# Both halves of a top-k on 32 partitions, an earlier turn of x3, and 40 dense passes whose result is unread

**Trace summary.** How to read it: one execution, slowest core, us unless ns; L and a number is a source line. 1 busy time by engine, 2 the same in 40 slices (tenths; PEclk the granted TensorE clock), 3 DMA queues, 4 the chain that set the end, 5 groups by cost and what they waited for, 6 DMA issues and landing times. The chain is left out here.

```text
span 700.3 us, 11491 instructions
## 1 busy us (share of the span) xinstructions
PE 581.5 (83%) x4384; PEld 545.7 (78%) x4384; DVE 380.1 (54%) x892; ACT 240.2 (34%) x454; POOL 171.3 (24%) x174
## 2 busy tenths in 40 slices
PE   5999999678899996988798869699207999999992
PEld 5989797547799986988697858578107999999992
DVE  3244243334453565337368873479983666666661
ACT  4541303006433534774385232243002222222220
POOL 0240504004310011002000100234107555546242
PEclk9999999879656997999798755899756999999997
DMA  9625223238102202020302000280002888777741
GB/s 305 189 51 153 74 73 84 62 104 150 43 1 51 52 2 56 10 52 2 64 2 51 1 13 1 72 197 25 24 0 57 203 223 217 200 200 191 209 116 13
DMA packets 38279, 62.92 MB, mean 90 GB/s; under 512 B 13812, under 2 KB 27828, under 8 KB 38228
## 3 DMA queue, kind: packets, MB, share of 16 engines
q1 hardware_dynamic: 33624, 58.71, 31.6%
q0 software_dynamic: 4608, 3.55, 3.3%
HBM read 51.62 MB, written 10.62 MB: 89 GB/s over the span
## 5 line engine op out<-in xcount | busy, mean ns | idle before, releaser
L1238 PE MATMUL bank<-xgm,wgm 128*128 128x144 f32 x384 | 82.5, 297 | 0.8 <-ACT xgm L1317 0.5
L1239 PE MATMUL bank<-xgr,wgr 128*128 128x144 f32 x384 | 80.1, 291 | 0.0
L938 POOL TENSOR_TENSOR pr<-pr,ri 72x288 f32<-72x288 f32 x32 | 21.2, 662 | 214.7 <-DVE ri L980 214.7
L1238 PEld LDWEIGHTS bank<-xgm,wgm 128*128 128x128 f32 x384 | 61.1, 195 | 3.3 <-issue 1.0
L1239 PEld LDWEIGHTS bank<-xgr,wgr 128*128 128x128 f32 x384 | 61.6, 195 | 0.0
L1322 ACT ACTIVATE sl<-bank 128x288 f32<-128x288 f32 x48 | 19.7, 411 | 111.6 <-PE bank L1239 111.6
L1388 POOL DMA_INDIRECT out<-ys,idx x32 | 50.3, 1573 | 12.2 <-POOL pspare L1385 7.3
L737 PE MATMUL bank<-pt,vm 72*128 72x72 f32 x256 | 47.8, 322 | 6.0 <-DVE os L987 5.7
L737 PEld LDWEIGHTS bank<-pt,vm 72*128 72x128 f32 x256 | 45.5, 247 | 7.1 <-ACT pt L882 6.4
L411 PE MATMUL bank<-xh,w1h 128*128 128x288 f32 x144 | 44.0, 305 | 7.7 <-DVE w1l L528 7.7
L1255 PE MATMUL bank<-wdh,ah 128*72 128x192 f32 x192 | 49.8, 259 | 0.7 <-DVE al L1450 0.7
(11 more groups left out here) (195 smaller groups left out, 1670.3 us busy)
## 6 DMA issues: line engine op xcount, KB each, us to landing
wgm<-in_Wgu SPq DMA_DIRECT2D x16, 768.0 KB, 5.6
wd<-in_Wd SPq DMA_DIRECT2D x16, 576.0 KB, 8.1
v_scratch<-vtok SPq DMA_DIRECT2D x12, 576.0 KB, 3.6
wgr<-in_Wgu SPq DMA_DIRECT2D x16, 384.0 KB, 7.2
vm<-v_scratch SPq DMA_DIRECT2D x8, 576.0 KB
xraw<-in_xT SPq DMA_DIRECT2D x3, 864.0 KB, 7.4
vtok<-in_W SPq DMA_DIRECT2D x6, 384.0 KB, 6.2
x3Tm<-in_Wqp SPq DMA_DIRECT2D x6, 384.0 KB, 3.3
```

The costliest lines, as they stand in the source:

```text
L938: pool.tensor_tensor(pr[:, n % 4, :, :], pr[:, n % 4, :, :], ri[:, n % 4, :].unsqueeze(2).broadcast_to([PAIR, BP, PAIR]), ALU.mult).then_i ...
L1238: pe.matmul(o, wgm[u][:, f:f + 128], xgm[u][:, :], start=True, stop=False)
L1239: ins = pe.matmul(o, wgr[u][:, f:f + 128], xgr[u][:, :], start=False, stop=True)
```

**Old kernel.**

| what | value |
|---|---|
| time, median of 3 runs | 704.23 us (704.1 to 704.82) |
| profiled execution | 702.06 us, span 700.3 us |
| TensorE busy | 581.5 us (83%), mean granted clock 0.873 |
| VectorE busy | 380.1 us (54%) |
| ScalarE busy | 240.2 us (34%) |
| two instructions of a product of 288 columns at the start of the last block | 0.96 us |
| activation table load | 1.28 us |

**Task.**

```python
h = relu(relu(patches @ W1 + b1) @ W2 + b2)
h = h + attention(layernorm(h)) @ W_proj + b_proj   # over the 8 heads of one token position group
x = layernorm(h)                                    # "x3" in the kernel
scores = sigmoid(x @ gate_weight.T)                 # N x 16
topk_score, topk_ids = lax.top_k(scores.T, 144)     # 16 experts, 144 tokens each
xg = x[topk_ids]
y = zeros.at[topk_ids].add((silu(xg @ Wg) * (xg @ Wu)) @ Wd * topk_score)
out = h + y + (silu(x @ Ws_g) * (x @ Ws_u)) @ Ws_d
```

**Change tried.** The gate weights stand in the second 16 columns of a wider tile, so that four products put the logits of the first half on 16 partitions and those of the second half on the next 16, in one bank; one Pick then runs on 32 partitions, and the merge is done after the turn. The 33 steps leave the last attention group. x3 of groups 0, 1 and 2 is turned among the q and k tiles two groups later (group 2's at the end) into bank 0. TensorE gets 40 dense passes into bank 3 that nothing reads: 12 and 16 in the first attention group, 4 in each of the others. The wait for the v stores moves from the end of the tile phase to the first users behind it.

```diff
-PICKS = {(3, 0): 3, (3, 1): 4, (3, 2): 4, (3, 3): 2, (3, 5): 4}
-PICKS_QK = 16
...
-        gm = sb("gm", [DM, 128])
+        gm = sb("gm", [DM, 128 + E])
...
+        def logits(pe, out, c):
+
+            first, second = slice(c * G, (c + 1) * G), slice(NA + c * G, NA + (c + 1) * G)
+            pe.matmul(out, gm[:, E:E + 128], x3Tm[:, first], start=True, stop=False)
+            pe.matmul(out, gr[:, E:E + 128], x3Tr[:, first], start=False, stop=False)
+            pe.matmul(out, gm[:, 0:128], x3Tm[:, second], start=False, stop=False)
+            return pe.matmul(out, gr[:, 0:128], x3Tr[:, second], start=False, stop=True)
...
-                for t in range(NT):
-                    sp.wait_ge(s_vout[t], 16 * NG)
                 sp.wait_ge(s_watt, 4 * 16)
...
-            S, PT, QK, X = (B[0], B[5]), B[2], (B[3], B[4], B[5]), B[3]
+            S, PT, QK, X = (B[0], B[5]), B[2], (B[3], B[4], B[5]), B[0]
...
+                v_stored(sp)
                 load_v(0, 0)
                 load_v(0, 1)
-                load_raw(sp, NQC + 1)
...
+                def unread(count):
+
+                    for _ in range(count):
+                        pe.matmul(QK[0][:, 0:G], wh[:, 0:128], x2h[:, 0:G], start=True, stop=True)
...
+                        if g >= 2 and i == 5:
+                            x3_main(g - 2)
+                        if g >= 2 and i == 9:
+                            x3_rest(g - 2)
...
                     scores(first + 1)
                     scores(first + 2)
+                    if g == 0:
+                        unread(12)
                     for b in range(NB - 2):
...
+                        if g == 0 and b < 4 or b == 3:
+                            unread(4)
                         if g and b < 3:
                             project(g - 1, 2, 2 * b + 2, 2 * b + 4)
-                        if g and b == 4:
-                            x3_main(g - 1)
...
-                            if g:
-                                x3_logits(g - 1)
...
+                    if g == 0:
+                        v_stored(act)
...
-                        if (g, b) in PICKS:
-                            dve.wait_ge(s_sc, 2)
-                            first_picks.steps(PICKS[g, b])
...
+                pe.wait_ge(s_zero, 1)
+                logits(pe, B[0][:, 0:G], 0).then_inc(s_rps, 1)
                 pe.wait_ge(s_ws, 2 * 16)
...
-                logits(pe, B[6][:, 0:G], slice(N - G, N)).then_inc(s_rps, 1)
+                logits(pe, B[6][:, 0:G], 1).then_inc(s_rps, 1)
...
-                act.activation(scB[:, 0:G], sel[:, N // 2:N // 2 + G], ACT.Copy).then_inc(s_sc, 1)
+                act.wait_ge(s_rps, 1)
+                act.activation(chances[:, 0:G], B[0][0:2 * E, 0:G], ACT.Sigmoid).then_inc(s_sc, 1)
...
-                first_picks = Pick(dve, scA, topsA, topiA, s_topA)
-                first_picks.n = sum(PICKS.values()) + PICKS_QK
-                first_picks.steps(3 * ROUNDS - first_picks.n)
-
-                dve.wait_ge(s_sc, NG + 1)
-                Pick(dve, scB, topsB, topiB, s_top).steps(3 * ROUNDS)
+                dve.wait_ge(s_sc, 2)
+                Pick(dve, chances, tops, topi, s_top).steps(3 * ROUNDS)
```

More of the change, by code:

```diff
@@ L182, in vit_moe_kernel @@
         bps = sb("bps", [T, D])
-        gm = sb("gm", [DM, 128])
[L184 to L188, removed]
+        gm = sb("gm", [DM, 128 + E])
+        gr = sb("gr", [KP, 128 + E])
+        sel = x3Tr128[KP:128]
+        chances = sel[:, 0:NA]
+        tops, topi = sel[:, N - 2 * CAP:N - CAP], sel[:, N - CAP:N].bitcast(U32)
         s_watt = sem("s_watt")
@@ L194, in vit_moe_kernel @@
         s_sc = sem("s_sc")
-        s_topA = sem("s_topA")
         s_rawm = sem("s_rawm")
@@ L217, in vit_moe_kernel @@
         bqks = sb("bqks", [128, NQK])
-        def logits(pe, out, ts):
-            pe.matmul(out, gm[:, :], x3Tm[:, ts], start=True, stop=False)
-            return pe.matmul(out, gr[:, :], x3Tr[:, ts], start=False, stop=True)
+        def logits(pe, out, c):
[4 more added lines that the diff above has]
+            return pe.matmul(out, gr[:, 0:128], x3Tr[:, second], start=False, stop=True)
         def load_raw(sp, c):
@@ L340, in _ @@
                 sp.wait_ge(s_id, 1)
-                sp.dma_start(gm[:, 0:E], gateT[0:DM, :]).then_inc(s_watt, 16)
-                sp.dma_start(gr[0:DR, 0:E], gateT[DM:D, :]).then_inc(s_watt, 16)
+                sp.dma_start(gm[:, E:2 * E], gateT[0:DM, :]).then_inc(s_watt, 16)
+                sp.dma_start(gr[0:DR, E:2 * E], gateT[DM:D, :]).then_inc(s_watt, 16)
                 def stores(g):
@@ L584, in vit_moe_kernel, with v_stored @@
         proj_ps = B[1][0:T, 0:D]
+        def v_stored(eng):
+            for t in range(NT):
+                eng.wait_ge(s_vout[t], 16 * NG)
         def h_rows(g, t):
@@ L679, in _ @@
                 sp.dma_start(kr[DR:KB, :, :], blocks[2:4].rearrange("p (t j) -> p t j", j=HEADS)).then_inc(s_blk, 16)
+                load_raw(sp, NQC + 1)
+                v_stored(sp)
                 load_v(0, 0)
                 load_v(0, 1)
-                load_raw(sp, NQC + 1)
                 for g in range(NG - 1):
@@ L695, in tile @@
                         pe.wait_ge(s_ev[i % 3], 8 * g + i // 3)
-                    elif g and i == 0:
-                        wait(pe, s_sc, g - 1)
                     elif g and i == 2:
@@ L709, in scores @@
                         pe.wait_ge(s_sub, n - 1)
+                    if n % NB == 0 and n >= 2 * NB:
+                        pe.wait_ge(s_x3r, n // NB - 1)
                     for p in range(BP):
@@ L755, in project @@
                         ins.then_inc(s_proj, 1)
+                def unread(count):
+                    for _ in range(count):
+                        pe.matmul(QK[0][:, 0:G], wh[:, 0:128], x2h[:, 0:G], start=True, stop=True)
                 def x3_main(g):
                     pe.wait_ge(s_xtok, g * NT + NT)
+                    pe.wait_ge(s_sub, (g + 2) * NB)
                     for t in range(NT):
@@ L767, in x3_rest @@
                     ins.then_inc(s_tp, 1)
[L769 to L772, removed]
                 pe.wait_ge(s_watt, 4 * 16)
@@ L804, in _ @@
                             scores(n + AHEAD)
+                        if g == 0 and b < 4 or b == 3:
+                            unread(4)
                         if g and b < 3:
                             project(g - 1, 2, 2 * b + 2, 2 * b + 4)
-                        if g and b == 4:
-                            x3_main(g - 1)
                         if b:
                             weigh(n - 1)
-                        if g and b == 4:
-                            x3_rest(g - 1)
                         if b == NB - 4:
@@ L819, in _ @@
                             project(g, 0, 4, HEADS)
-                            if g:
-                                x3_logits(g - 1)
                 turn_probs(LAST - 1)
                 weigh(LAST - 2)
+                x3_main(NG - 2)
                 turn_probs(LAST)
                 weigh(LAST - 1)
-                project(NG - 1, 1, 0, HEADS)
+                project(NG - 1, 1, 0, 4)
+                x3_rest(NG - 2)
+                project(NG - 1, 1, 4, HEADS)
                 weigh(LAST)
@@ L868, in x3_main @@
                     act.activation(x3Tm[:, g * G:(g + 1) * G], X[:, 0:G], ACT.Copy).then_inc(s_x3m, 1)
-                def chances(g):
-                    act.wait_ge(s_rps, g + 1)
-                    act.activation(sel[:, g * G:(g + 1) * G], X[0:E, 0:G], ACT.Sigmoid).then_inc(s_sc, 1)
                 def exps(n):
@@ L895, in _ @@
                     first = g * NB
+                    if g == 0:
+                        act.wait_ge(s_watt, 4 * 16)
                     for i in range(NQK):
@@ L906, in _ @@
                             output(first - 3)
+                        if g >= 2 and i == 6:
+                            x3_main(g - 2)
                         if g and i == 8:
@@ L1003, in _ @@
                             output_low(first - 1)
-                        if g == NG - 1 and 7 < i < 7 + PICKS_QK + 1:
-                            dve.wait_ge(s_sc, 2)
-                            first_picks.steps(1)
+                        if g >= 2 and i == 11:
+                            x3_rest(g - 2)
                     if g:
                         add_rows(dve, g - 1, 1)
+                    if g == 0:
+                        v_stored(dve)
                     centre(first)
@@ L1024, in _ @@
                             output_low(n - 1)
-                        if g and b == 3:
+                        if g and b == 4:
                             close_rows(dve, link, g - 1)
-                        if g and b == 4:
-                            x3_rest(g - 1)
                         if g == 0 and b == 0:
@@ L1038, in _ @@
                 output_low(LAST - 1)
+                output_low(LAST)
+                x3_rest(NG - 2)
                 add_rows(dve, NG - 1, 1)
```

(50 more changed lines are left out.)

**Effect.** Change in run time: -8.2%.

The changed kernel took 646.4 us (643.3 to 650.3, 4 runs) against 704.5 us for the kernel before: a ratio of 0.9179, with an interval of 0.9126 to 0.9231. The range of the prediction, 665 to 692 us, lies above it. The kernel before runs at either of two levels, at about 704 us in all runs of this comparison and at about 690 us in 16 of its 26 runs beside the experiments, whose ratios are all against the lower one. In the last comparison the change is worth 44.7 us (690.4 to 645.7 us, ratio 0.9354, 0.9328 to 0.938).

The account below looks back on a forecast made before the run. VectorE's selection was taken to set the end, with the experts' gathers waiting for it. Gains of 10 + 9 + 3 + 3 = 25 us gave 679 us, between 665 and 692; chance of faster 0.93.

Parts of the forecast that it names:

- a shorter selection in the last block: Last block: 18 rounds remain on 32 partitions, 45.2 us, so gathers start at 515 instead of 525 us: 10 us less.
- the last attention group without picks: Last attention group: with its 33 selection steps gone it should look like its neighbours, 9 us less.
- a later wait for the v stores: Waiting for the v stores later than the end of the tile phase should give 3 us.
- the dense passes: First attention group: 28 passes cost 4 to 7 us, return up to 12 if the clock lifts; all 40 net 3 us.
- the slower outcome: Clock stays low, x3's turning stalls the middle groups' tiles, late chances eat the selection's gain: about 708 us; slower 0.05.
- 14 us of VectorE's time: Last attention group: the steps among its batches cost 17 x 0.84 = 14 us of VectorE.
- The start: Last block: the selection rounds start at 466 us, after the second chances' logits, table load and sigmoid; the old run began at 458.97.
- the 0.96 us of the forecast: Last block: time one logits product takes, used to put four more products at about 2 to 4 us.

Follow-up runs that it names:

- the last comparison: The unaltered changed kernel, run again on one chip as partner of the run without the first group's 28 passes: 645.71 us, ratio to the kernel before 0.9354.

**Why the prediction was wrong: the way x3's turn was weighed, and the size of the picks.**

The forecast was 25 us off 704, made of 10 us from a shorter selection in the last block, 9 us from the last attention group without picks, 3 us from a later wait for the v stores and 3 us net from the dense passes. Measured were 58 us against 704.5 us, and 44.7 us in the last comparison, where the kernel before took 690.4 us and the changed one 645.7. The main cause is that waits and work left the queues of the attention groups: putting x3's turn back alone cost 15 us, for which the forecast had nothing, and moving the 33 early steps out alone shortened the last group by 16.7 us (11.8 us by the times), for which it had 9. Seven rounds fewer of the selection in the last block gave 13.9 us instead of 10. The passes are a side matter, at 3.0 us.

- **The turn of x3 was given no gain.** It stood in the prediction only as a risk, in the sentence on the slower outcome. In the kernel before TensorE reaches the transposes of x3 in the fifth batch of a group, and waits there for rows that VectorE has not yet normalised (4.0 us in the second group), and again for a copy (1.4 us); the weighing behind them in its queue waits too. On TensorE's timeline before:

```profile
270.93 0.74 PE L760 MATMUL bank<-ident,xtok 96*128 96x96 f32 x3 [4.00 <-DVE xtok L136]
271.47 1.02 PE L737 MATMUL bank<-pt,vm 72*128 72x72 f32 x4
...
275.84 0.74 PE L766 MATMUL bank<-ident,xtok 96*128 96x96 f32 x3 [1.44 <-ACT x3Tm L868]
```

  The title calls the new turn earlier, but it stands later: the same transposes are now among the dense tiles behind the batches, 37.4 us behind the second group's first scores instead of 23.3. The rows written by 264.4 us are turned at 273.7. There is no idle time ahead of them:

```profile
273.66 0.41 PE L770 MATMUL bank<-ident,xtok 96*128 96x96 f32 x3
...
278.35 0.41 PE L776 MATMUL bank<-ident,xtok 96*128 96x96 f32 x3
```

  With the turn alone put back the changed kernel took 661.75 us instead of 646.4: 15 us, of which 13.4 lie in the three groups' stages (10.1 in the second and third, which otherwise vary by 0.4 us). TensorE's waits for the turn were back too, 16.3 us in all. The wait was there to be read before the change, as the second longest of TensorE in the last group (4.9 us for x3's rows), and the diff moves that very instruction. The page "TensorE: Matmul & The Clock Gate" of the Trainium skill, in its section "The mechanism", says that products keep their program order ("strict FIFO, no reordering"); the weighing that starts behind the late transposes agrees with it.

- **The picks in the last group were sized too small.** The 9 us were a guess at how the stage would look beside its neighbours, below the 14 us of VectorE's time that the prediction itself worked out. With the 33 early steps merely moved into the last block the stage fell by 16.7 us, from 70.9 to 54.1, at a VectorE busy time that fell by 15.8. TensorE ran the same 426 matmuls in both; its idle time fell by only 3.6 us, from 13.5 to 9.9, while its busy time fell by 13.1, from 57.3 to 44.2, at a granted clock of 0.87 instead of 0.66. So most of the gain came by way of the clock, for which the forecast had no term of its own. Ahead of the weighing TensorE waited as follows for VectorE to empty a bank, first with the steps and then without them:

```profile
PE bank L737 <- DVE os L987: 4.8, 3, 2.1
...
PE bank L737 <- DVE os L987: 2.0, 2, 1.5
```

  Since only the steps were moved, they are what lowered the clock; that they did it through such waits between the batches fits these rows, but no run shows it apart. By the times of that run the gain is 11.8 us, still more than 9.

- **The selection was 14 us, not 10.** The mechanism was right: a step is as long on 32 partitions as on 16, so 54 steps take 45.1 us. The start was put 7 us later than the old one in the span; within the last block it is 3.8 us later (13.1 against 9.3 us). The logits ran at 0.48 to 0.5 us per pair (the 0.96 us of the forecast were read where the granted clock was 0.50), the table load of 1.28 us and the sigmoid of 0.41 us follow, and the normalised rows came in time.

- **The passes were sized rightly, but by a hedge.** The forecast set a price of 4 to 7 us against up to 12 us if the clock rose, took 3 us net for all 40, and 3.0 us were measured against the changed kernel without the first group's 28 passes (648.75 and 645.71 us). Put alone into the kernel before, the 40 passes gave a ratio of 1.0006 (0.9955 to 1.0057), and the stages of the three later groups did not move; beside the 704 us from which the forecast starts the same 691.75 us would look like a gain of 12 us. A single profile would have said 8 us: the first group took 65.5 us in one execution without passes and 57.5 in one with them. But it also took 60.0 us without and 61.2 us with them in others. Over all eight profiles the mean granted clock of that stage was 0.86 to 0.94 with its 28 passes and 0.69 to 0.83 without them, which speaks for a lift, only a smaller one than that pair of profiles shows.

- **The later wait for the v stores** agrees in size with 3 us, but isn't shown: the first scores began between 175.3 and 180.1 us in five profiles with the later wait and between 179.4 and 183.8 in three with the old one. It was not tried alone.

The parts close roughly: 13.9 us of selection, 13.4 of x3's turn, 11.8 to 16.7 of picks and 3.0 of passes are 42 to 47 us, against 44.7 measured beside 690.4. The 58 us beside 704.5 us are not closed: 13 us or so of them stand in no part. The only profile of the kernel before, of 702 us, has the first group's batches at the low clock from end to end, which is a likely place for them: with the passes alone put in, that stage was 9.6 us shorter and the profiled execution 8.5 us. No execution of the kernel before at 690 us was profiled, so the place stays open.

**What to carry to other kernels.**

An instruction that waits in the middle of an in-order queue of short, chained batches costs about its wait in every turn of the loop (here 16.3 us of waits and 15 us of time): look in the list of waits for what TensorE itself waits for, and when a diff moves that instruction, count the wait times the number of groups as a term of the sum. Work put on an engine "in the shadow" is free only while that engine doesn't pace the stage: here 17 steps of the selection among the batches, 14 us, cost 12 to 17, and 16 among dense tiles, 13 us, about 2. And a stage whose clock comes and goes can't be sized from one profile of each kernel: pair the times on one chip.

**What the runs showed of the hardware.**

The steps of the selection cost the same on 16 and on 32 partitions: 757 ns for a MAX8 and 747 ns for a FIND_INDEX8 over 576 elements in both kernels. The Trainium skill, "VectorE: DVE Perf Modes", in its section on the TRN2 errata, gives an operation's cost by elements in the free dimension with no term for partitions; the traces agree on that. The formula of its table, 58 cycles plus the elements at 0.96 GHz, would make an estimate of 660 ns. The same section says that this row comes out too short, and gives 151 cycles plus the elements for a float32 tensor_tensor add, which would make an estimate of 757 ns here; the measured 757 and 747 ns decide, and are near the second.

TensorE's clock can stay at its lower level, 1.2 GHz, while the engine's rows are full. In the kernel before the first group's thin products ran so, behind 2.83 us of idleness, in window after window:

```profile
187.90:193.90 6.00, 6.00 (x47) 6.00 (x45) 4.35 (x12) 1.59 (x4) 1.99 (x3) 0.50 0.00 0
193.90:199.90 6.00, 6.00 (x38) 5.94 (x37) 3.91 (x11) 2.18 (x6) 0.66 (x1) 0.50 0.01 3
199.90:205.90 6.00, 6.00 (x38) 5.89 (x38) 2.70 (x8) 1.82 (x6) 1.32 (x2) 0.50 0.00 0
```

In the kernel after it fell at 179.3 us, and rose again at 182.5 us, behind scores of the same kind and ahead of the first dense pass. On TensorE's timeline after:

```profile
179.33 0.45 PE L718 MATMUL bank<-km,qm 128*72 128x72 f32 x2
...
182.21 0.45 PE L718 MATMUL bank<-km,qm 128*72 128x72 f32 x2
182.45 0.39 PE L720 MATMUL bank<-kr,qr 66*72 66x72 f32 x2
182.68 0.29 PE L718 MATMUL bank<-km,qm 128*72 128x72 f32 x2
...
183.43 1.82 PE L764 MATMUL bank<-x2h,wh 128*128 128x288 f32 x12
```

So the passes did not raise it in that execution, and full rows did not raise it in the other. In the changed kernel without any pass it rose as well, and fell again; in the same stretch with them it stayed up. Windows without, then with the passes:

```profile
179.10:185.10 6.00, 4.92 (x49) 4.80 (x50) 2.33 (x6) 1.73 (x2) 0.86 (x2) 0.72 0.95 167
185.10:191.10 6.00, 4.40 (x43) 4.28 (x44) 4.01 (x11) 2.03 (x5) 1.99 (x3) 0.64 0.16 26
191.10:197.10 6.00, 6.00 (x37) 5.94 (x37) 3.98 (x10) 1.93 (x6) 0.66 (x1) 0.50 0.01 3
...
184.80:190.80 6.00, 5.13 (x61) 4.91 (x60) 4.00 (x12) 2.03 (x5) 2.00 (x4) 1.00 0.18 29
```

The page "TensorE: Matmul & The Clock Gate" of the Trainium skill, in its section "What's actually happening", knows two states of the clock, 1.2 and 2.4 GHz; the windows agree, with 0.50 and 1.00 and mixtures where it changes inside. Why it rose with the changed kernel and not in the profile of the kernel before is not settled here.
